# One more block in a vector operation, one operation less per LSTM step

## Chip, cores, metric

One core of one Trainium2 chip runs the kernel. The metric is the device time of the whole program in microseconds, from the first to the last instruction with what lies around it. Before the change the median of three runs is 474.87 us (474.56 to 475.65).

## What is computed

The input is cut to what matters here. An LSTM runs over 128 time steps for 32 sequences, with 128 features in its state; its output goes through a shared two-layer network and through 2 of 8 expert networks, and both are added to the input.

```
def step(carry, xw_t):
    prev_h, prev_c = carry
    a = xw_t + prev_h @ Wh
    i = sigmoid(a[:, :H]); f = sigmoid(a[:, H:2*H]); o = sigmoid(a[:, 2*H:3*H])
    g = tanh(a[:, 3*H:])
    next_c = f * prev_c + i * g
    next_h = o * tanh(next_c)
    return ((next_h, next_c), next_h)
...
normed  = hs * rsqrt(mean(hs*hs) + 1e-8) * norm_weight
shared  = relu(normed @ sw1 + sb1) @ sw2 + sb2
probs   = sigmoid(normed @ router_w.T); top 2 of 8, scores normed to weights
routed  = sum over the 2 experts of weight * (relu(normed @ ew1 + eb1) @ ew2 + eb2)
out     = x + shared + routed
```

## The kernel before, in words

The program is written by hand for five engines, each with its own list of instructions in a fixed order, and semaphores between them. A loop over `s` (the steps of the plan `PLAN`) runs on every engine; the first 128 values of `s` are the steps of the LSTM. Behind the recurrence the plan hangs the other work on steps: groups of four steps (128 rows) are turned and normed (`rows`, `turns_rows`), the router sorts them into tiles of one expert (`route`, in five chunks of 8, 6, 8, 8 and 2 groups), and units of 128 rows go through an expert's two layers (`layer1` at L944 to L949, `layer2` at L962 and L964). After the last step of the LSTM PE goes on with units alone, and at the end rows are gathered by GpSimd (L491), weighted and added on VectorE (L789, L791) and stored.

The state is kept with the features on the partitions, so each gate of a step is a tile of 128 partitions by 32 numbers (`N`). One step goes round four engines' instructions:

- PE multiplies the previous state with the recurrent weights (L878). The state is split into two 16-bit parts, `h_a` and `h_b`; eight matmuls read `h_a` and may begin when it is there, four read `h_b`. They add onto products of `x` that lie in the bank already (L838).
- ScalarE turns all four gates of the step from PSUM by one tanh (L521) into `gates[s % 2]`, whose blocks 0 to 4 are i, f, o, g and the cell state c. A sigmoid is made of the tanh of half the argument, as (tanh + 1) / 2.
- VectorE forms i times g and f times c together in `uv` (L800), adds them into the next cell state (L803), and then scales the o gate into `o_scaled` (L804).
- ScalarE takes the tanh of the cell state (L530).
- VectorE multiplies `o_scaled` with it, once into 16 bits (`h_a`, L808) and once into 32 (`hs`, L809), and takes the difference as `h_b` (L811).

On VectorE the list of a step is L800, L803, L804, L808, L809, L811, then what the plan has put on this step: reductions and splits of the weights in the early steps (L659, L680, L686, L691), a group's norm (L815, L821), copies out of PSUM (L777, L780), the router's operations (L707 to L770). An operation there stands in front of the next step's L800. PE's list has the step's matmuls first, then the group's, then a unit of the expert networks, then the products of `x` for later steps.

Block 4 of `gates` holds the doubled cell state, so that `uv[0] = (i' + 1) g`, `uv[1] = (f' + 1) c`, where i' and f' are the tanh values; `H_SCALE` is 4096.

In the setup GpSimd fills constants in the order `ident` (L435, L436), `b_raw` (L438), `zeros` (L439) and others; the first DMA of the gate bias waits for the fill of `b_raw`, and its landing is waited for at L625.

Of the kernel before, what the change touches and what calls it, by code (L numbers as in the profile page):

```python
# [8 lines left out]
ALU = mybir.AluOpType  # L9
# [4 lines left out]
N = 32  # L14
# [201 lines left out]
def adaln_ffn_kernel(nc, x, cond, Wx, Wh, b, nw, rw, sw1, sb1, sw2, sb2, ew1, eb1, ew2, eb2, out):  # L216
    ctx = ExitStack()
    with ctx:
        def sb(name, shape, dt=F32):
            return ctx.enter_context(nc.sbuf_tensor(name, shape, dt))  # L220
# [4 lines left out]
        def sem(name):  # L225
            return ctx.enter_context(nc.semaphore(name))
# [42 lines left out]
        w1_peak, w1_max, w1_most, w1_top, w1_top_inv = (sb(n, [D, 1]) for n in ("w1_peak", "w1_max", "w1_most", "w1_top", "w1_top_inv"))  # L269
        w1_col, bias_unit, z_unit = (sb(n, [D, 1]) for n in ("w1_col", "bias_unit", "z_unit"))  # L270

        gates = [sb(f"gates{s}", [128, GATES + 1, N]) for s in range(2)]
        uv = sb("uv", [128, 2, N])
        tanh_c = sb("tanh_c", [128, N])
        o_scaled = sb("o_scaled", [128, N])

        square = sb("square", [128, D])
        sum_sq, sum_eps, rms = sb("sum_sq", [128, G]), sb("sum_eps", [128, G]), sb("rms", [128, G])
# [47 lines left out]
        s_w1_hi, s_w1_lo = sem("w1_hi_done"), sem("w1_lo_done")  # L326
        s_bias = sem("gate_bias_step")
        s_part = [sem(f"bias_part{j}") for j in range(len(PARTS))]
        s_gates, s_gates_act, s_uv, s_c, s_tanh_c, s_o, s_ha, s_hs, s_h = (sem(n) for n in (
            "gates_summed", "gates_tanh", "uv_done", "cell_done", "tanh_c_done", "o_scaled_done", "h_a_done", "hs_done", "h_done"))  # L330
        s_misc, s_misc_read = sem("misc_written"), sem("misc_read")
        s_square, s_raw, s_rms, s_eps, s_probs = (sem(n) for n in (
            "squares_summed", "logits_summed", "rms_done", "eps_added", "probs_done"))
# [92 lines left out]
        @block.gpsimd  # L426
        def _(pool):
            count = [0]

            def ordered(ins):  # L430
                count[0] += 1
                ins.then_inc(s_const_step, 1)
                pool.wait_ge(s_const_step, count[0])

            ordered(nc.gpsimd.memset(ident[:, :], 0.0))  # L435
            ordered(nc.gpsimd.affine_select(out=ident[:, :], in_=ident[:, :], compare_op=ALU.not_equal, fill=1.0, base=0,  # L436
                                            pattern=[[-1, 128]], channel_multiplier=1))
            nc.gpsimd.memset(b_raw[:, :, :], 0.0).then_inc(s_consts, 1)  # L438
            nc.gpsimd.memset(zeros[:, :], 0.0).then_inc(s_consts, 1)  # L439
            nc.gpsimd.memset(ones[:, :], 1.0)  # L440
            nc.gpsimd.memset(mask[:, :, :], 0.0)
            nc.gpsimd.memset(eps_rms[:, :], EPS_RMS * D * H_SCALE * H_SCALE / (X_SCALE * X_SCALE))
            nc.gpsimd.memset(minus_half[:, :], -0.5)
            ordered(nc.gpsimd.memset(upper[:, :], 1.0))
            ordered(nc.gpsimd.affine_select(out=upper[:, :], in_=upper[:, :], compare_op=ALU.is_gt, fill=0.0, base=0,
                                            pattern=[[1, 128]], channel_multiplier=-1))
            ordered(nc.gpsimd.memset(before[:, :, :], 1.0))
            ordered(nc.gpsimd.affine_select(out=before[:, :, :], in_=before[:, :, :], compare_op=ALU.is_gt,
                                            fill=0.0, base=0, pattern=[[1, E], [-1, E]], channel_multiplier=0))
            ordered(nc.gpsimd.memset(upto[:, :, :], 128.0))  # L450
            ordered(nc.gpsimd.affine_select(out=upto[:, :, :], in_=upto[:, :, :], compare_op=ALU.is_ge,
                                            fill=0.0, base=0, pattern=[[1, E], [-1, E]], channel_multiplier=0))
            for i in range(MG):
                nc.gpsimd.memset(tile_edge[:, i:i + 1], 128.0 * i)
            for i in range(tile_first.shape[1]):
                nc.gpsimd.memset(tile_first[:, i:i + 1], 128.0 * i)
            for i in range(QU):
                last = nc.gpsimd.memset(place_value[:, i:i + 1], 8.0 ** i)
            last.then_inc(s_consts, 1)

            for s in range(PLAN.end):
                g = turns_rows(s)
                if g is not None:
                    if g == 0:
                        pool.wait_ge(s_consts, 3)
                    pool.wait_ge(s_square, g + 1)
                    nc.gpsimd.tensor_tensor(sum_eps[:, g:g + 1], sum_sq[:, g:g + 1], eps_rms[:, :], ALU.add).then_inc(s_eps, 1)  # L467
                    pool.wait_ge(s_eps, g + 1)
                    nc.gpsimd.tensor_tensor(rms[:, g:g + 1], sum_eps[:, g:g + 1], minus_half[:, :], ALU.pow).then_inc(s_rms, 1)
                for g in range(G):  # L470
                    if PLAN.scatter[g] == s:
                        c = chunk_of(g)
                        j = g - first_group(c)
                        if j == 0:
                            pool.wait_ge(s_place, c + 1)
                            pool.wait_ge(s_zeroed[c], 16)
                        pool.wait_ge(s_misc_read, MISC.of("rows", g) + 1)
                        for w in range(2):
                            pool.indirect_dma_start(x_sorted[c][:, :], bass.IndirectOffsetOnAxis(place[c][:, w, j:j + 1], 0),  # L479
                                                    x_row[:, g, :, :].rearrange("p k d -> p (k d)"), None).then_inc(s_scatter[c], 16)  # L480
                if s in PLAN.gather:
                    g = PLAN.gather[s]
                    c = chunk_of(g)
                    j = g - first_group(c)
                    if j == 0:
                        done = max(q.r for q in PLAN.routed if q.chunk == c) + 1
                        for i in range(EO_SLOTS):
                            pool.wait_ge(s_eo_out[i], 16 * PLAN.stores_before(i, done))
                    wait(pool, s_final, g - G_SLOTS + 1)
                    for w in range(2):  # L490
                        pool.indirect_dma_start(got[g % G_SLOTS][:, w, :], None, eo_sorted[c][:, :],  # L491
                                                bass.IndirectOffsetOnAxis(place[c][:, w, j:j + 1], 0)).then_inc(s_got[g % G_SLOTS], 16)
# [81 lines left out]
        def _(dve):  # L574
# [218 lines left out]
            for s in range(PLAN.end):  # L793
                now, nxt = gates[s % 2], gates[(s + 1) % 2]
                if has_step(s):
                    dve.wait_ge(s_gates_act, s + 1)
                    if s == 0:
                        dve.wait_ge(s_zero_c, 1)
                    wait(dve, s_c, s)
                    nc.vector.scalar_tensor_tensor(uv[:, :, :], now[:, 0:2, :], 1.0, now[:, 3:5, :], ALU.add, ALU.mult).then_inc(s_uv, 1)  # L800
                    dve.wait_ge(s_uv, s + 1)

                    nc.vector.scalar_tensor_tensor(nxt[:, GATES, :], uv[:, 1, :], 0.5, uv[:, 0, :], ALU.mult, ALU.add).then_inc(s_c, 1)  # L803
                    nc.vector.tensor_scalar(o_scaled[:, :], now[:, 2, :], 1.0, H_SCALE / 2, ALU.add, ALU.mult).then_inc(s_o, 1)  # L804
                    dve.wait_ge(s_tanh_c, s + 1)
                    dve.wait_ge(s_o, s + 1)
                    cols = step_cols(s)
                    nc.vector.tensor_tensor(h_a[:, cols], o_scaled[:, :], tanh_c[:, :], ALU.mult).then_inc(s_ha, 1)  # L808
                    nc.vector.tensor_tensor(hs[:, cols], o_scaled[:, :], tanh_c[:, :], ALU.mult).then_inc(s_hs, 1)  # L809
                    dve.wait_ge(s_hs, s + 1)  # L810
                    nc.vector.tensor_tensor(h_b[:, cols], hs[:, cols], h_a[:, cols], ALU.subtract).then_inc(s_h, 1)  # L811
                g = turns_rows(s)
                if g is not None:
                    dve.wait_ge(s_square, g + 1)
                    nc.vector.tensor_reduce(raw_logits[:, g, :], misc_ps[:, D:D + 3 * E].rearrange("p (k e) -> p e k", k=3),  # L815
                                            AX.X, ALU.add).then_inc(s_raw, 1)
                prepare(s)
                g = turns_rows(s - 1)
                if g is not None:
                    dve.wait_ge(s_hi, g + 1)  # L820
                    nc.vector.scalar_tensor_tensor(x_row[:, g, 1, :], misc_ps[:, 0:D], rms[:, g:g + 1], x_row[:, g, 0, :],  # L821
                                                   ALU.mult, ALU.subtract).then_inc(s_misc_read, 1)
                if s in PLAN.out_at:
                    take_eo(PLAN.out_at[s])
                for c in range(NC):
                    route(c, s)
                if s in PLAN.final:
                    final(PLAN.final[s])
# [191 lines left out]
```

## Time and profile before

| | |
|---|---|
| median of three runs | 474.87 us |
| profiled execution, its own time | 475.01 us |
| its span, first to last instruction | 473.3 us |
| PE matmul busy | 399.7 us, 84% of the span, 4870 instructions |
| VectorE busy | 239.7 us, 51%, 1136 instructions |
| ScalarE busy | 206.1 us, 44%, 582 instructions |
| GpSimd busy | 154.6 us, 33%, 246 instructions |
| mean granted TensorE clock | 0.931 |
| chain of work that ended last | PE 70%, VectorE 14%, ScalarE 7%, issue 6% |

The profiled execution is one run; what is summed from its rows is set against its own 475.01 us, which lies 0.14 us above the median. Its span leaves out 1.7 us around the first and the last instruction. Busy time is the sum over the whole run, and the stages differ much, so the prediction reads them apart.

### The profile page before, as it was taken

What the parts mean: (1) busy time and instruction counts of PE and PEld (TensorE: products, weight loads), DVE (VectorE), ACT (ScalarE), POOL (GpSimd) and SP (SyncE); (2) the same over time, 40 slices, a digit from 0 to 9 for tenths busy, and PEclk for the clock granted to TensorE, in tenths of its full rate; (3) what the DMA queues carried; (4) which work ended last, traced back from release to release, by engine and by line L of the source; (5) the groups of instructions that cost most, each with busy time, mean ns of one, the idle gap of its engine ahead of it and who ended that gap; (6) DMA issues with size and microseconds to landing.
All of it is one profiled execution on the core that took longest, in us unless ns stands there. A gap on an engine that the chain in (4) does not pass through costs nothing.

```text
span 473.3 us, 14213 instructions
## 1 busy us (share of the span) xinstructions
PE 399.7 (84%) x4870; PEld 351.4 (74%) x4870; DVE 239.7 (51%) x1136; ACT 206.1 (44%) x582; POOL 154.6 (33%) x246
## 2 busy tenths in 40 slices
PE   3766686559669999999999999999999999999950
PEld 3544475349448889999987999988878998888840
DVE  5686866684553764455677444664863132001231
ACT  2334766544334455455544455545533332322310
POOL 5000100016610055006701655710057772001751
PEclk9999998558758999999999999999999999999985
DMA  5562360491041235123431323243134446122331
GB/s 176 191 180 87 95 186 1 119 244 47 34 102 24 38 85 103 46 64 80 99 73 40 114 81 85 58 102 46 42 97 117 112 97 135 40 68 64 90 107 28
DMA packets 83707, 42.50 MB, mean 90 GB/s; under 512 B 37779, under 2 KB 80183, under 8 KB 83642
## 3 DMA queue, kind: packets, MB, share of 16 engines
q1 hardware_dynamic: 79258, 32.68, 27.9%
q0 software_dynamic: 4096, 8.40, 6.2%
q8 instruction: 45, 0.74, 0.7%
q10 hardware_dynamic: 288, 0.52, 0.3%
q14 instruction: 20, 0.16, 0.1%
HBM read 11.63 MB, written 21.36 MB: 70 GB/s over the span
## 4 chain that ended last, share of the span: by engine, by line
PE 70%; DVE 14%; ACT 7%; issue 6%; DMA 1%; POOL 1%; POOLq 0%; DVEq 0%; ACTq 0%
PE eo_ps L964 26%; PE gate_ps L878 8%; PE z_ps L947 7%; PE z_ps L944 7%; PE z_ps L949 6%; PE z_ps L948 6%; PE gate_ps L838 4%; ACT gates L521 3%; PE eo_ps L962 3%; DVE uv L800 2%; ACT tanh_c L530 2%; DVE gates L803 2%; DVE h_a L808 2%; PE gate_ps L834 1%; PE misc_ps L892 1%
## 5 line engine op out<-in xcount | busy, mean ns | idle before, releaser
L964 PE MATMUL eo_ps<-w,h 128*128 (+1 forms) x1048 | 148.6, 285 | 0.0
L964 PEld LDWEIGHTS eo_ps<-w,h 128*128 128x128 f32 x1048 | 127.5, 192 | 2.4 <-issue 0.2
L516 ACT ACTIVATE h<-z_ps,z_unit 128x512 f32<-128x512 f32 x131 | 89.6, 684 | 82.4 <-PE z_ps L949 78.5
L947 PE MATMUL z_ps<-x_parts,w 128*128 128x128 f16 x524 | 101.1, 224 | 0.1
L949 PE MATMUL z_ps<-x_parts,w 128*128 128x128 f16 x524 | 101.2, 223 | 0.0
L948 PE MATMUL z_ps<-x_parts,w 128*128 128x128 f16 x524 | 100.2, 222 | 0.0
L521 ACT ACTIVATE gates<-gate_ps,unit 128x128 f32<-128x128 f32 x128 | 47.0, 367 | 88.8 <-PE gate_ps L878 83.0
L491 POOL DMA_INDIRECT got<-eo_sorted,place x64 | 61.3, 957 | 67.3 <-DMA eo_sorted<-eo_sb 45.5
L878 PEld LDWEIGHTS gate_ps<-h_a,wh_parts 128*128 128x128 f16 x1016 | 42.2, 100 | 51.1 <-DVE h_a L808 49.0
L479 POOL DMA_INDIRECT x_sorted<-x_row,place x64 | 62.7, 980 | 52.5 <-DVE place L758 35.2
L878 PE MATMUL gate_ps<-h_a,wh_parts 128*128 128x32 f16 x1016 | 47.1, 181 | 37.6 <-DVE h_a L808 37.6
L800 DVE SCALAR_TENSOR_TENSOR uv<-gates 128x64 f32<-128x64 f32 x128 | 28.8, 225 | 93.7 <-ACT gates L521 92.7
L467 POOL TENSOR_TENSOR sum_eps<-sum_sq,eps_rms 128x1 f32<-128x1 f32 x32 | 6.4, 199 | 185.6 <-ACT square L527 185.5
L838 PE MATMUL gate_ps<-x_t,wx 128*128 128x128 f32 x256 | 63.6, 340 | 0.0
L948 PEld LDWEIGHTS z_ps<-x_parts,w 128*128 (+1 forms) x524 | 52.4, 100 | 14.4 <-issue 1.6
L530 ACT ACTIVATE tanh_c<-gates 128x32 f32<-128x32 f32 x128 | 29.4, 229 | 70.7 <-DVE gates L803 70.4
L944 PE MATMUL z_ps<-picks,bias 96*128 96x512 bf16 x131 | 51.2, 391 | 6.8 <-issue 6.8
L947 PEld LDWEIGHTS z_ps<-x_parts,w 128*128 (+1 forms) x524 | 51.7, 99 | 3.2 <-issue 0.3
L838 PEld LDWEIGHTS gate_ps<-x_t,wx 128*128 128x128 f32 x256 | 51.7, 239 | 1.8
L949 PEld LDWEIGHTS z_ps<-x_parts,w 128*128 (+1 forms) x524 | 51.7, 99 | 1.5
L780 DVE COPY eo_sb<-eo_ps 128x512 f32<-128x512 f32 (+1 forms) x26 | 17.2, 660 | 57.6 <-PE eo_ps L964 57.6
L808 DVE TENSOR_TENSOR h_a<-o_scaled,tanh_c 128x32 f16<-128x32 f32 x128 | 24.8, 193 | 25.6 <-ACT tanh_c L530 24.2
(152 smaller groups left out, 488.7 us busy)
## 6 DMA issues: line engine op xcount, KB each, us to landing
eo_sorted<-eo_sb SPq DMA_DIRECT2D x21, 256.0 KB, 2.4
x_sorted<-zeros SPq DMA_DIRECT2D x3, 1472.0 KB, 7.8
x_all<-in_x_dram SPq DMA_DIRECT2D x32, 64.0 KB
w_raw<-in_L_ffn_ew_dram SPq DMA_DIRECT2D x2, 1024.0 KB, 7.7
w<-in_L_ffn_ew_dram SPq DMA_DIRECT2D x4, 512.0 KB, 7.2
x_rows<-x_row SPq DMA_DIRECT2D x8, 256.0 KB, 2.8
out_dram<-x_all SPq DMA_DIRECT2D x32, 64.0 KB
x_sorted<-zeros SPq DMA_DIRECT2D x1, 1216.0 KB, 11.4
```

The lines of the kernel that those rows point to most:

```text
L479: pool.indirect_dma_start(x_sorted[c][:, :], bass.IndirectOffsetOnAxis(place[c][:, w, j:j + 1], 0), x_row[:, g, :, :].rearrange("p k d -> ...
L491: pool.indirect_dma_start(got[g % G_SLOTS][:, w, :], None, eo_sorted[c][:, :], bass.IndirectOffsetOnAxis(place[c][:, w, j:j + 1], 0)).then ...
L516: nc.scalar.activation(h[u % H_SLOTS][:, :], z_ps[u % Z_SLOTS][:, :], ACT.Relu, scale=z_unit[:, 0:1]).then_inc(s_relu, 1)
L521: nc.scalar.activation(gates[s % 2][:, 0:GATES, :], gate_ps[(s // GS) % 2][:, :].rearrange("p (g t n) -> p g t n", g=GATES, n=N)[:, :, s % ...
L530: nc.scalar.activation(tanh_c[:, :], gates[(s + 1) % 2][:, GATES, :], ACT.Tanh, scale=0.5).then_inc(s_tanh_c, 1)
L838: nc.tensor.matmul(gate_ps[g % 2][:, k * 128:(k + 1) * 128], wx[:, k * D:(k + 1) * D], x_t[g % 2][:, :], start=False, stop=False, skip_gro ...
L878: last = nc.tensor.matmul(bank[:, c0:c0 + N], wh_parts[:, w, k * D:(k + 1) * D], state[:, cols], start=False, stop=(s % GS == GS - 1), ski ...
L944: nc.tensor.matmul(z[:, :], bias[:, e, :], picks[:, :, :].rearrange("p k c -> p (k c)"), start=True, stop=False, skip_group_check=True)
L947: nc.tensor.matmul(out_k, w1[:, 0, k, e, :], parts[:, 0, cols], start=False, stop=False, skip_group_check=True)
L948: nc.tensor.matmul(out_k, w1[:, 0, k, e, :], parts[:, 1, cols], start=False, stop=False, skip_group_check=True)
L949: last = nc.tensor.matmul(out_k, w1[:, 1, k, e, :], parts[:, 0, cols], start=False, stop=(k == KT - 1), skip_group_check=True)
L964: last = nc.tensor.matmul(eo, h[u % H_SLOTS][:, k * 128:(k + 1) * 128], w2[:, k, e, :], start=False, stop=(k == KT - 1), skip_group_check= ...
```

## The change

The operation that forms `uv` takes a third block. `gates` gets a sixth block, filled once with the constant 2048 (`H_SCALE / 2`) by two fills on GpSimd at the very start of its list; with it, `uv[2] = (o' + 1) * 2048`, which is what `o_scaled` held. The operation L804, its tile and its semaphore go; `h_a` and `hs` read `uv[2]`. The order of everything else is as before on every engine. Lines of the changed kernel are one higher up to the operation of `uv` (L801) and one lower behind the removed line.

```diff
-        gates = [sb(f"gates{s}", [128, GATES + 1, N]) for s in range(2)]
-        uv = sb("uv", [128, 2, N])
+        gates = [sb(f"gates{s}", [128, GATES + 2, N]) for s in range(2)]
+        uv = sb("uv", [128, 3, N])
         tanh_c = sb("tanh_c", [128, N])
-        o_scaled = sb("o_scaled", [128, N])
...
+            for i in range(2):
+                nc.gpsimd.memset(gates[i][:, GATES + 1, :], H_SCALE / 2)
             ordered(nc.gpsimd.memset(ident[:, :], 0.0))
...
-                    nc.vector.scalar_tensor_tensor(uv[:, :, :], now[:, 0:2, :], 1.0, now[:, 3:5, :], ALU.add, ALU.mult).then_inc(s_uv, 1)
+                    nc.vector.scalar_tensor_tensor(uv[:, :, :], now[:, 0:3, :], 1.0, now[:, 3:6, :], ALU.add, ALU.mult).then_inc(s_uv, 1)
                     dve.wait_ge(s_uv, s + 1)
 
                     nc.vector.scalar_tensor_tensor(nxt[:, GATES, :], uv[:, 1, :], 0.5, uv[:, 0, :], ALU.mult, ALU.add).then_inc(s_c, 1)
-                    nc.vector.tensor_scalar(o_scaled[:, :], now[:, 2, :], 1.0, H_SCALE / 2, ALU.add, ALU.mult).then_inc(s_o, 1)
                     dve.wait_ge(s_tanh_c, s + 1)
-                    dve.wait_ge(s_o, s + 1)
                     cols = step_cols(s)
-                    nc.vector.tensor_tensor(h_a[:, cols], o_scaled[:, :], tanh_c[:, :], ALU.mult).then_inc(s_ha, 1)
-                    nc.vector.tensor_tensor(hs[:, cols], o_scaled[:, :], tanh_c[:, :], ALU.mult).then_inc(s_hs, 1)
+                    nc.vector.tensor_tensor(h_a[:, cols], uv[:, 2, :], tanh_c[:, :], ALU.mult).then_inc(s_ha, 1)
+                    nc.vector.tensor_tensor(hs[:, cols], uv[:, 2, :], tanh_c[:, :], ALU.mult).then_inc(s_hs, 1)
```

## Rows read from the trace of the kernel before

**Rows 1.** Page, part 2: granted clock of PE in 40 slices of 11.8 us, in tenths
```profile
PEclk9999998558758999999999999999999999999985
```
**Rows 2.** Windows: us, PE busy (count), PEld, DVE, ACT, POOL, PE clock, DMA share, GB/s
```profile
12.70:54.00 41.30, 26.86 (x291) 20.00 (x290) 30.10 (x152) 18.50 (x67) 3.04 (x8) 1.00 0.44 130
...
139.90:347.00 207.10, 200.93 (x2740) 184.16 (x2741) 118.66 (x594) 104.80 (x309) 68.23 (x92) 0.99 0.30 69
```
**Rows 3.** Waits of PE, whole run: total us, times, longest
```profile
PE gate_ps L878 <- DVE h_a L808: 37.6, 44, 2.4
...
PE misc_ps L901 <- DVE offset L751: 1.8, 2, 1.1
...
PE z_ps L993 <- DVE w_most L664: 1.0, 1, 1.0
...
PE misc_ps L908 <- DVE x_row L821: 0.7, 1, 0.7
```
**Rows 4.** Timeline of one step: start us, duration us, engine, line, operation
```profile
33.46 0.37 ACT L521 ACTIVATE gates<-gate_ps,unit 128x128 f32<-128x128 f32 x1 [0.49 <-PE gate_ps L878]
...
33.86 0.23 DVE L800 SCALAR_TENSOR_TENSOR uv<-gates 128x64 f32<-128x64 f32 x1
34.12 0.19 DVE L803 SCALAR_TENSOR_TENSOR gates<-uv 128x32 f32<-128x32 f32 x1
34.23 0.17 DVE L804 TENSOR_SCALAR o_scaled<-gates 128x32 f32<-128x32 f32 x1
34.35 0.23 ACT L530 ACTIVATE tanh_c<-gates 128x32 f32<-128x32 f32 x1 [0.52 <-DVE gates L803]
34.61 0.19 DVE L808 TENSOR_TENSOR h_a<-o_scaled,tanh_c 128x32 f16<-128x32 f32 x1 [0.20 <-ACT tanh_c L530]
...
35.51 0.37 ACT L521 ACTIVATE gates<-gate_ps,unit 128x128 f32<-128x128 f32 x1 [0.94 <-PE gate_ps L878]
```
**Rows 5.** VectorE's groups by shape: busy us, mean ns, idle before
```profile
L800 DVE SCALAR_TENSOR_TENSOR uv<-gates 128x64 f32<-128x64 f32 x128 | 28.8, 225 | 93.7 <-ACT gates L521 92.7
L808 DVE TENSOR_TENSOR h_a<-o_scaled,tanh_c 128x32 f16<-128x32 f32 x128 | 24.8, 193 | 25.6 <-ACT tanh_c L530 24.2 <-DVE o_scaled L804 0.4
...
L789 DVE SCALAR_TENSOR_TENSOR x_all<-got,share,x_all 128x128 f32<-128x128 f32 x32 | 11.2, 350 | 21.2 <-DMA got<-eo_sorted,place 20.9 <-issue 0.2
...
L754 DVE TENSOR_TENSOR picked<-chosen,offset 128x128 f32<-128x128 f32 x3 | 0.9, 291 | 0.1
```
**Rows 6.** Waits of VectorE: us in total, times, longest
```profile
DVE h_a L808 <- ACT tanh_c L530: 24.2, 118, 0.5
```
**Rows 7.** GpSimd and VectorE in the setup, from the timeline
```profile
1.24 0.29 POOL L436 TENSOR_SCALAR_AFFINE_SELECT ident<-ident 128x128 f32<-128x128 f32 x1 [0.24 <-POOL ident L435]
...
4.20 0.15 DVE L592 TENSOR_TENSOR pick_sum<-ident 96x4 f32<-96x4 f32 x1
...
5.57 0.15 POOL L450 MEMSET upto<- 128x64 f32 x1
```
**Rows 8.** The tile o_scaled, all 128: min/median/max ns
```profile
L804 DVE TENSOR_SCALAR o_scaled<-gates x128: 168/174/420, 13.6 to 347.4; 128x32 f32<-128x32 f32 x128
```
**Rows 9.** Windows of 2 us around the falls and rises of the clock
```profile
78.00:80.00 2.00, 0.39 (x5) 0.20 (x3) 1.76 (x7) 0.88 (x4) 0.00 (x0) 1.00 0.01 4
...
108.00:110.00 2.00, 1.92 (x18) 1.53 (x16) 1.09 (x7) 0.97 (x5) 1.10 (x3) 0.50 0.10 33
...
112.00:114.00 2.00, 2.00 (x35) 1.88 (x34) 0.94 (x6) 1.07 (x4) 1.44 (x2) 1.00 0.10 33
...
122.00:124.00 2.00, 0.91 (x14) 0.66 (x14) 1.23 (x8) 1.04 (x4) 1.39 (x3) 1.00 0.17 61
...
142.00:144.00 2.00, 2.00 (x24) 1.75 (x22) 0.00 (x0) 1.01 (x2) 0.00 (x0) 0.50 0.00 0
```
**Rows 10.** Timeline of ScalarE, one step in a low stretch of the clock
```profile
131.50 0.37 ACT L521 ACTIVATE gates<-gate_ps,unit 128x128 f32<-128x128 f32 x1 [0.49 <-PE gate_ps L878]
...
133.55 0.37 ACT L521 ACTIVATE gates<-gate_ps,unit 128x128 f32<-128x128 f32 x1 [0.94 <-PE gate_ps L878]
```

More of the change, by code:

```diff
@@ L328, in adaln_ffn_kernel @@
         s_part = [sem(f"bias_part{j}") for j in range(len(PARTS))]
-        s_gates, s_gates_act, s_uv, s_c, s_tanh_c, s_o, s_ha, s_hs, s_h = (sem(n) for n in (
-            "gates_summed", "gates_tanh", "uv_done", "cell_done", "tanh_c_done", "o_scaled_done", "h_a_done", "hs_done", "h_done"))
+        s_gates, s_gates_act, s_uv, s_c, s_tanh_c, s_ha, s_hs, s_h = (sem(n) for n in (
+            "gates_summed", "gates_tanh", "uv_done", "cell_done", "tanh_c_done", "h_a_done", "hs_done", "h_done"))
         s_misc, s_misc_read = sem("misc_written"), sem("misc_read")
```

## The prediction

> **What bounds the kernel now.** I read the page's slices first, for TensorE's clock: it is full for 70 us, falls twice by 150 us, and is full again until the tail [rows 1]. Then the windows, for how much of a stage PE works: from 12.7 to 54 us PE works 26.86 of 41.3 us, from 139.9 to 347 us it works 200.93 of 207.1 [rows 2]. So there are two regimes, and the change touches the LSTM's steps in both. In the second PE has a unit of the expert networks to do in each step and is itself the bound; the recurrence waits for PE, and a step that is ready some tens of nanoseconds later is not noticed.
>
> The table of waits tells in how many steps the opposite holds. PE stood still 44 times, 37.6 us in all, until VectorE had written `h_a` [rows 3]. That makes 44 steps of 128 in which the round trip sets the pace. Four more stops of PE hang on VectorE operations that stand behind the step's own ones in VectorE's list (`w1_most`, `x_row`, and `offset` twice) [rows 3]. 48 stops in all.
>
> Then one such step in order of time [rows 4]. The next step's gates start 2.05 us after this one's (33.46 to 35.51). The reader is to see who follows whom: gates end at 33.83, `uv` starts at 33.86; `uv` ends at 34.09, the cell state starts at 34.12; that ends at 34.31, tanh starts at 34.35; that ends at 34.58, `h_a` starts at 34.61. Each link follows the one before by some 0.03 us. `o_scaled` is in none of them: it starts 0.11 us behind the cell state, runs 0.17 us and is over at 34.40, when the tanh has run for 0.05 us. VectorE is then idle for 0.20 us, and the row names the tanh as what ended it.
>
> **The change part by part.**
>
> *The removed operation (L804).* It costs VectorE 0.17 us a step, and its cover is the tanh with its handover, which the cell state's end starts and which takes 0.30 us to `h_a`'s start. All the idle time that `o_scaled` ended before `h_a` is 0.4 us, against 24.2 us that the tanh ended [rows 5], in 118 of 128 steps [rows 6]. The gain on the path is 0, at most 0.4 us if that idle time lay in steps in which PE waits. I take 0. If the cover were gone (a tanh shorter by 0.18 us) the removal would gain; nothing here shortens it. The second wait in front of `h_a` goes as well. The links with one wait and those with two take the same 0.03 us [rows 4], so that is 0 too.
>
> *The longer operation (L800).* It goes from 64 to 96 numbers a partition, and the cell state waits for the whole of it, though it reads only the first two blocks. An operation on two tensors takes 193 ns at 32 numbers (L808) and `uv` itself 225 ns at 64 [rows 5]: 32 to 33 ns for 32 more. From 64 to 128 the rows give 66 ns for a product of two tensors (225 to 291, if L800's time is taken for the 64) and 125 ns for the form that also reads a column (350) [rows 5], so 33 or 63 ns for each 32. I take 33, since two of the three differences say so and L800 reads no column: 258 ns. The bounds are 33 and 63.
>
> It lies between the gates and the cell state, so all of it is on the round trip. In the 44 steps and at the four other stops it moves PE's next start: 48 x 33 ns = 1.6 us; at 63 ns it would be 3.0 us. In the other 80 or so steps it is covered by PE's unit and costs 0; it would cost if the unit were gone.
>
> *What is late next.* PE's work in the steps behind a stop is as long as before, so a delay is handed on. DMAs of sorted rows, GpSimd's scatters and the router's operations hang on the same steps and move with them. In steps where VectorE was still busy with the router when the gates came, it does 33 ns more before `h_a`, and the 0.17 us that it no longer does lay in a wait for the tanh. So VectorE gets nothing back there either.
>
> *The two fills on GpSimd.* They stand ahead of `ident`. A fill of 64 numbers takes 0.15 us [rows 7], so two of 32 take 0.1 to 0.3 us. `ident` is ready at 1.53 us and VectorE's first use starts at 4.20 [rows 7]: 2.7 us of cover. The fill of `b_raw` and the DMAs behind it move by the same 0.3 us at most; I give that 0, with 0.3 as its upper bound, if the bias landed just in time.
>
> *Sum.* 0 + 1.6 + 0 = 1.6 us. Against the profiled execution this is 475.01 + 1.6 = 476.6; against the median of 474.87 it is **476.5 us**, 0.34% more. About 0.2%, or 0.95 us, is what a measurement of this kernel can tell from no change.
>
> **A rule weighed.** The tile's rows show `o_scaled` at 174 ns in the middle and 420 ns at most [rows 8], so something holds it up now and then. The Trainium skill, SBUF — State Buffer, "Who interferes with whom", says that a VectorE operation in a mode that uses both ports and a GpSimd operation shut each other out, and that an operation with two inputs in SBUF contends only with GpSimd operations that read SBUF. By that rule the change takes 128 chances of such a stall away, and the sum would be 1.2 us instead of 1.6.
>
> **The rivals.**
>
> 1. *Faster: a VectorE operation less is worth its own slot.* If `h_a` could not start before `o_scaled` had left the engine, each removal would free the 0.11 us by which the next operation follows. Its place is between the cell state and `h_a`, its price 44 x 0.11 = 4.8 us, and the net is 1.6 - 4.8 = -3.2 us: 471.7 us. It decides from the point at which `o_scaled` ends later than the tanh. For it: VectorE is busy 51% of the time and more in the early stage (30.10 of 41.3 us [rows 2]). Against it: 0.18 us between the two ends in [rows 4], and 118 waits for the tanh [rows 6]. Chance 0.05. The Trainium skill, VectorE: DVE Perf Modes, "Rules for kernel authors", advises to minimize the count of operations in a chain; that is this rival.
>
> 2. *Nothing to see: the delay is swallowed.* PE's stops could overlap with something that does not move, such as a transfer that lands at its own time, or a stop may be shorter than 33 ns. Or the second low stretch of the clock shrinks. PE has units again from 139.9 us on, and the slice from 142 us, at 8 tenths [rows 1], has the low clock for some 3 to 4 us; so PE worked 5 us at 24 matmuls in 2 us instead of 35 [rows 9], and they would be 3.4. That gives 1.6 us back, and 474.9. Against it: a longer round trip leaves PE idler, not busier, and nearly all that PE does follows the steps. The time is 474.9 to 475.8; chance 0.17.
>
> 3. *Slower by much: the clock.* The granted clock fell to 0.50 (1.2 GHz) near 80 us, behind 2 us in which PE worked 0.39, and near 124 us, behind 2 us in which it worked 0.91 [rows 9]. A longer round trip makes PE idler by 1.6%. It was back at full by 112 us. If the first low stretch reached 7 us further, over the units that follow, they would be done at 18 to 24 matmuls in 2 us, not 35 [rows 9], so by the mean of 21 they would take 11.7 us: 4.7 more, 481.2 us. Against it: a step that waits takes 2.05 us at the low clock (131.50 to 133.55) as at the full one [rows 4, 10], so the pattern of work barely moves. Chance 0.10.
>
> 4. *Slower: the longer operation costs 63 ns for its 32 numbers.* 48 x 63 ns = 3.0 us, 477.9 us. Chance 0.05.
>
> **How the numbers follow.** The forecast keeps 0.63. It gives 476.5 us; its own spread is 475.6 to 477.3, from the number of stops (44 to 48), 0.4 us that the removal may give, 0.3 us that the fills may cost, and three runs that lay 1.1 us apart. The range is to hold eight in ten. It takes in rival 4 and the upper part of rival 2, and leaves out the clock, rival 1 and the rest of rival 2: 475.1 to 478.1 us. Faster by over 0.2% (under 473.9) is rival 1: 0.05. Within 0.2% (to 475.8) is rival 2 and the lower edge of the forecast: 0.17 + 0.04 = 0.21. Slower by over 0.2% is the rest, 0.59 + 0.10 + 0.05 = 0.74.
>
> **What would show it.** In the changed kernel's profile `uv` should stand at about 258 ns, and the start of the cell state 33 ns later behind `uv`'s start; the idle time of VectorE before `h_a` should grow from 0.20 to about 0.30 us, for the empty slot of `o_scaled`; steps in which PE waits should take 2.08 us where they took 2.05. Steps in which PE does not wait should keep their length, and the stops of PE should be as many. The busy time of VectorE should fall by 128 x (174 - 33) ns = 18 us [rows 5, 8], to some 222, and the time should rise all the same. The forecast is wrong if steps that wait take no longer, if `uv` is far from 258 ns, or if the low stretches of the clock begin or end elsewhere by more than the shift of the steps.

## The result and the profile after

The changed kernel takes 476.76 us (median of 20 runs, 475.45 to 478.11), the kernel before in the same comparison 475.00 us (20 runs, 474.05 to 476.22). The ratio is 1.0035, with a 95% interval from 1.0024 to 1.0045: 1.7 us slower (1.1 to 2.1). 476.5 us had been forecast.

The page of the changed kernel, its head with the busy times and the granted clock in 40 slices, and two of its groups (busy us, mean ns, idle before):

```profile
span 475.5 us, 13959 instructions
...
PE 400.5 (84%) x4870; PEld 352.1 (74%) x4870; DVE 230.8 (49%) x1008; ACT 205.3 (43%) x582; POOL 154.7 (33%) x248
...
PEclk9999999557758999999999999999999999999985
...
L877 PE MATMUL gate_ps<-h_a,wh_parts 128*128 128x32 f16 x1016 | 47.0, 181 | 38.9 <-DVE h_a L807 38.8
L801 DVE SCALAR_TENSOR_TENSOR uv<-gates 128x96 f32<-128x96 f32 x128 | 33.0, 258 | 93.0 <-ACT gates L522 92.1
```

VectorE has 128 operations and 8.9 us less to do (239.7 before), and the run is longer. What was freed became idle time of VectorE in front of `h_a`. `uv` takes 258 ns, where it took 225 [rows 5]. PE's busy time is the same within 0.8 us. The low stretches of the clock lie in the same slices as before [rows 1], with digits that differ by at most one.

The step that [rows 4] show, in the timeline of the changed kernel (VectorE and ScalarE):

```profile
33.61 0.37 ACT L522 ACTIVATE gates<-gate_ps,unit 128x128 f32<-128x128 f32 x1 [0.49 <-PE gate_ps L877]
...
34.01 0.26 DVE L801 SCALAR_TENSOR_TENSOR uv<-gates 128x96 f32<-128x96 f32 x1
34.30 0.19 DVE L804 SCALAR_TENSOR_TENSOR gates<-uv 128x32 f32<-128x32 f32 x1
34.53 0.23 ACT L531 ACTIVATE tanh_c<-gates 128x32 f32<-128x32 f32 x1 [0.55 <-DVE gates L804]
34.79 0.19 DVE L807 TENSOR_TENSOR h_a<-uv,tanh_c 128x32 f16<-128x32 f32 x1 [0.30 <-ACT tanh_c L531]
...
35.70 0.37 ACT L522 ACTIVATE gates<-gate_ps,unit 128x128 f32<-128x128 f32 x1 [0.94 <-PE gate_ps L877]
```

The cell state starts 0.29 us behind the start of `uv` (0.26 before), VectorE's idle time in front of `h_a` has grown from 0.20 to 0.30 us by the slot of the operation that went, and the next gates start 2.09 us after these (2.05 before).

PE's waits over the whole run: total us, times, longest. They answer to [rows 3].

```profile
PE gate_ps L877 <- DVE h_a L807: 38.8, 44, 2.5
PE z_ps L943 <- issue: 7.1, 20, 1.2
...
PE misc_ps L900 <- DVE offset L752: 2.0, 2, 1.1
```

The stops for `h_a` are 44 as before, and 1.2 us longer in sum. ScalarE's rows for the gates of steps 0, 54 and 127 divide the LSTM in two. Before the change they are

```profile
12.84 0.37 ACT L521 ACTIVATE gates<-gate_ps,unit 128x128 f32<-128x128 f32 x1 [4.33 <-PE gate_ps L864]
...
139.70 0.37 ACT L521 ACTIVATE gates<-gate_ps,unit 128x128 f32<-128x128 f32 x1 [0.49 <-PE gate_ps L878]
...
346.29 0.37 ACT L521 ACTIVATE gates<-gate_ps,unit 128x128 f32<-128x128 f32 x1 [0.88 <-PE gate_ps L878]
```

and in the changed kernel

```profile
12.66 0.37 ACT L522 ACTIVATE gates<-gate_ps,unit 128x128 f32<-128x128 f32 x1 [3.94 <-PE gate_ps L863]
...
141.38 0.37 ACT L522 ACTIVATE gates<-gate_ps,unit 128x128 f32<-128x128 f32 x1 [0.49 <-PE gate_ps L877]
...
348.27 0.37 ACT L522 ACTIVATE gates<-gate_ps,unit 128x128 f32<-128x128 f32 x1 [0.79 <-PE gate_ps L877]
```

So the first 54 steps took 128.72 us for 126.86, 1.9 us more, and the last 73 took 206.89 for 206.59, 0.3 us more. Two steps of the first half make single jumps that do not come from `uv`: step 15 is 0.2 us shorter and step 24 is 0.5 us longer (both are taken up below). Without them 1.6 us are left, in 46 steps that are each some 33 ns longer.

### The profile page after: what moved, and what is told of

It is laid out like the page before. It is cut to its first block, busy times and chain, and to the rows that moved or that the text cites. A ratio compares the mean times of both kernels' runs of the same rounds, so it can differ in the third digit from the quotient of the medians.

```text
span 475.5 us, 13959 instructions
## 1 busy us (share of the span) xinstructions
PE 400.5 (84%) x4870; PEld 352.1 (74%) x4870; DVE 230.8 (49%) x1008; ACT 205.3 (43%) x582; POOL 154.7 (33%) x248
## 3 DMA queue, kind: packets, MB, share of 16 engines
q0 software_dynamic: 4096, 8.40, 6.2%
## 4 chain that ended last, share of the span: by engine, by line
PE 70%; DVE 13%; ACT 7%; issue 6%; POOL 1%; DMA 1%; POOLq 0%; SPq 0%; DVEq 0%; ACTq 0%
PE eo_ps L963 25%; PE gate_ps L877 8%; PE z_ps L946 7%; PE z_ps L943 7%; PE z_ps L948 6%; PE z_ps L947 6%; PE gate_ps L837 4%; ACT gates L522 3%; DVE uv L801 3%; PE eo_ps L961 3%; ACT tanh_c L531 2%; DVE gates L804 2%; DVE h_a L807 2%; PE gate_ps L833 1%; PE misc_ps L891 1%
## 5 line engine op out<-in xcount | busy, mean ns | idle before, releaser
L946 PE MATMUL z_ps<-x_parts,w 128*128 128x128 f16 x524 | 101.7, 224 | 0.1
L948 PE MATMUL z_ps<-x_parts,w 128*128 128x128 f16 x524 | 101.5, 224 | 0.0
L801 DVE SCALAR_TENSOR_TENSOR uv<-gates 128x96 f32<-128x96 f32 x128 | 33.0, 258 | 93.0 <-ACT gates L522 92.1
L946 PEld LDWEIGHTS z_ps<-x_parts,w 128*128 (+1 forms) x524 | 51.8, 99 | 3.6 <-issue 0.3
L948 PEld LDWEIGHTS z_ps<-x_parts,w 128*128 (+1 forms) x524 | 51.8, 99 | 1.5
L807 DVE TENSOR_TENSOR h_a<-uv,tanh_c 128x32 f16<-128x32 f32 x128 | 24.7, 193 | 37.8 <-ACT tanh_c L531 37.5
```

Source lines behind the costliest of these rows:

```text
L801: nc.vector.scalar_tensor_tensor(uv[:, :, :], now[:, 0:3, :], 1.0, now[:, 3:6, :], ALU.add, ALU.mult).then_inc(s_uv, 1)
L946: nc.tensor.matmul(out_k, w1[:, 0, k, e, :], parts[:, 0, cols], start=False, stop=False, skip_group_check=True)
L948: last = nc.tensor.matmul(out_k, w1[:, 1, k, e, :], parts[:, 0, cols], start=False, stop=(k == KT - 1), skip_group_check=True)
```

## The experiments

Each ran 5 to 12 times, beside the kernel before, so its ratio is against that. Lines are those of the kernel named.

**Does the removed operation count?** The changed kernel with the operation put back:

```diff
                     nc.vector.scalar_tensor_tensor(nxt[:, GATES, :], uv[:, 1, :], 0.5, uv[:, 0, :], ALU.mult, ALU.add).then_inc(s_c, 1)
+                    nc.vector.tensor_scalar(o_scaled[:, :], now[:, 2, :], 1.0, H_SCALE / 2, ALU.add, ALU.mult).then_inc(s_o, 1)
                     dve.wait_ge(s_tanh_c, s + 1)
+                    dve.wait_ge(s_o, s + 1)
```

> The changed kernel with the o gate's operation put back beside the three-block one (its result is written and not read; h_a still waits for it). Theory (only the round trip's own links count): the operation lies under the tanh, so this is as slow as the changed kernel, 1.7 us above the kernel before (1.0035). Rival (a VectorE operation costs its slot of 0.11 us in each of 44 steps that wait): 1.7 + 4.8 = 6.5 us above. Profile: h_a follows the tanh by 0.03 us either way by the theory.

477.12 us, ratio 1.0036 (1.0020 to 1.0051), against 1.0035 (1.0024 to 1.0045) without it. The operation comes at no cost that these intervals can tell; the rival's 6.5 us are out. From the other side, the kernel before without the operation:

```diff
-                    nc.vector.tensor_scalar(o_scaled[:, :], now[:, 2, :], 1.0, H_SCALE / 2, ALU.add, ALU.mult).then_inc(s_o, 1)
-                    dve.wait_ge(s_o, s + 1)
...
-                    nc.vector.tensor_tensor(h_a[:, cols], o_scaled[:, :], tanh_c[:, :], ALU.mult).then_inc(s_ha, 1)
+                    nc.vector.tensor_tensor(h_a[:, cols], now[:, 2, :], tanh_c[:, :], ALU.mult).then_inc(s_ha, 1)
```

> The kernel before without the o gate's operation and without the wider one: h_a and hs read the o gate's tanh as it is, so the o gate's shift and scaling are left out of the computation. Theory: 0 against the kernel before (within 0.4 us, less where the few long o_scaled operations held h_a up). Rival of the slot: 4.8 us faster (0.990).

474.38 us, ratio 0.9981 (0.9969 to 0.9993): 0.9 us faster (0.3 to 1.5), not 4.8. The middle of that is above the 0.4 us that were allowed for, its lower end is not. This kernel's numbers differ, and with them the router's tiles, so I made one that drops the operation and still computes the whole: the scale of the state is 2 instead of 4096, which makes `H_SCALE / 2` one, and `(o' + 1)` goes into the products.

```diff
-H_SCALE = 2.0 ** 12
+H_SCALE = 2.0
...
-                    nc.vector.tensor_tensor(h_a[:, cols], o_scaled[:, :], tanh_c[:, :], ALU.mult).then_inc(s_ha, 1)
+                    nc.vector.scalar_tensor_tensor(h_a[:, cols], now[:, 2, :], 1.0, tanh_c[:, :], ALU.add, ALU.mult).then_inc(s_ha, 1)
```

> The o gate's operation gone and nothing put in its place on the path: h_a and hs are formed as (o' + 1) times the tanh, and the scale of the state is 2 where it was 4096, so uv keeps two blocks. Theory: as the kernel before within 0.4 us (the operation lay under the tanh, and both forms take 192 to 193 ns at 32 numbers). Rival 1, from the run without the o gate's operation (0.9981): 0.9 us faster, because that operation does cost something in the later steps. Rival 2 (its slot): 4.8 us faster.

474.70 us, ratio 0.9989 (0.9980 to 0.9998). Of the kernels that compute the whole it has the lowest ratio, 0.5 us (0.1 to 1.0) below the kernel before; the last run of this section, which keeps the operation, has 0.9991 and is not told from it. Two of its groups:

```profile
L799 DVE SCALAR_TENSOR_TENSOR uv<-gates 128x64 f32<-128x64 f32 x128 | 28.7, 224 | 94.2 <-ACT gates L520 93.4
...
L805 DVE SCALAR_TENSOR_TENSOR h_a<-gates,tanh_c 128x32 f16<-128x32 f32 x128 | 24.6, 192 | 37.8 <-ACT tanh_c L529 37.8
```

`h_a` takes 192 ns in the fused form (193 before), so the o gate's factor is had for nothing there. What the half microsecond is was not isolated. One part can be read in step 15 of the kernel before, in which PE waits for `h_a`:

```profile
45.85 0.23 ACT L530 ACTIVATE tanh_c<-gates 128x32 f32<-128x32 f32 x1 [0.57 <-DVE gates L803]
...
46.37 0.19 DVE L808 TENSOR_TENSOR h_a<-o_scaled,tanh_c 128x32 f16<-128x32 f32 x1 [0.46 <-ACT tanh_c L530]
```

`h_a` starts 0.29 us behind the tanh there and not 0.03, though `o_scaled` took its usual 0.17. The four profiled kernels that have this operation once all show it. Those without it do not, and their step 15 is 0.1 to 0.2 us shorter; but neither do the two below that have more such operations, so the cause is open. The table of waits puts this delay down to the tanh, so the 0.4 us of the prediction do not hold it. Another candidate is an `o_scaled` that starts while GpSimd's operation for a gather runs and is over only at the end of that:

```profile
217.30 0.96 POOL L491 DMA_INDIRECT got<-eo_sorted,place  x1 [0.30 <-issue]
...
217.84 0.42 DVE L804 TENSOR_SCALAR o_scaled<-gates 128x32 f32<-128x32 f32 x1
...
218.37 0.19 DVE L808 TENSOR_TENSOR h_a<-o_scaled,tanh_c 128x32 f16<-128x32 f32 x1
```

Here `h_a` is 0.18 us behind the tanh (which ended at 218.19) instead of 0.03. Three steps of the 128 look like this (81, 97 and 109; in 97 GpSimd's operation is a scatter), and PE did not wait for this one.

**Where does the cover end?** Spare operations of the same kind ahead of `o_scaled` in the kernel before:

```diff
+                    for i in range(1):
+                        nc.vector.tensor_scalar(o_spare[i][:, :], now[:, 2, :], 1.0, H_SCALE / 2, ALU.add, ALU.mult)
                     nc.vector.tensor_scalar(o_scaled[:, :], now[:, 2, :], 1.0, H_SCALE / 2, ALU.add, ALU.mult).then_inc(s_o, 1)
```

> The kernel before with one more o gate operation ahead of o_scaled (into a spare tile that nothing reads). o_scaled then ends 0.11 us later, still 0.06 us ahead of the tanh. Theory: the cover holds, 0 against the kernel before (under 0.4 us). Rival (an operation costs its slot): 4.8 us above.

476.32 us, ratio 1.0011 (0.9996 to 1.0025): nothing that can be told from the kernel before, at most 1.2 us. With `range(3)`:

> The kernel before with three more such operations. o_scaled then ends 0.33 us later, 0.16 us behind the tanh. Theory: the cover is used up and h_a starts some 0.15 us later in each of the 46 to 48 stops, 7 us above the kernel before (1.015); VectorE's idle time before h_a is then ended by o_scaled. Rival of the slot: 3 x 4.8 = 14.5 us above.

486.51 us, ratio 1.0234 (1.0215 to 1.0254): 11.1 us, between the 7 expected and the rival's 14.5. VectorE and the tanh in its timeline, the latter from ScalarE's rows of the same window:

```profile
33.52 0.19 DVE L804 SCALAR_TENSOR_TENSOR gates<-uv 128x32 f32<-128x32 f32 x1
33.63 0.34 DVE L806 TENSOR_SCALAR o_spare<-gates 128x32 f32<-128x32 f32 x3
33.89 0.17 DVE L807 TENSOR_SCALAR o_scaled<-gates 128x32 f32<-128x32 f32 x1
34.17 0.19 DVE L811 TENSOR_TENSOR h_a<-o_scaled,tanh_c 128x32 f16<-128x32 f32 x1
...
33.75 0.23 ACT L531 ACTIVATE tanh_c<-gates 128x32 f32<-128x32 f32 x1 [0.52 <-DVE gates L804]
```

The tanh ends at 33.98 and `h_a` starts 0.19 us behind it, where it was 0.03: 0.16 us a step, as expected. So the step's own delay was sized right and 48 of them make 7.7 us; the other 3.4 us needed another place. In the profile the first 54 steps took 6.8 us more than before the change and the last 73 took 5.3, where the theory had next to nothing. The next run has the same kind of excess.

**How does the time go with the operation's length?** Six blocks instead of three, the last three read by nobody:

```diff
-nc.vector.scalar_tensor_tensor(uv[:, :, :], now[:, 0:3, :], 1.0, now[:, 3:6, :], ALU.add, ALU.mult).then_inc(s_uv, 1)
+nc.vector.scalar_tensor_tensor(uv[:, :, :], now[:, 0:6, :], 1.0, now[:, 3:9, :], ALU.add, ALU.mult).then_inc(s_uv, 1)
```

> The changed kernel with six blocks in the operation (128x192) where it has three; the last three blocks are not read. Theory: 33 ns for each block beyond two, so the operation takes 225 + 4 x 33 = 357 ns, and 48 stops x 132 ns = 6.3 us above the kernel before (1.0133), a little less if steps turn from waiting to not waiting. Rival (the 1.7 us came from the two fills or from the clock, not from the operation's length): as the changed kernel, 1.7 us above.

484.60 us, ratio 1.0191 (1.0173 to 1.0209): 9.1 us, more than the 6.3 expected and five times the changed kernel's. The operation itself is as long as expected:

```profile
L801 DVE SCALAR_TENSOR_TENSOR uv<-gates 128x192 f32<-128x192 f32 x128 | 45.8, 358 | 86.6 <-ACT gates L522 85.9
```

The groups now give 225, 258 and 358 ns at 64, 96 and 192 numbers: 33 ns for each 32. The Trainium skill, VectorE: DVE Perf Modes, "The TRN2 errata", has (N + 151) / 0.96 for a two-tensor addition in 32 bits, which gives 224, 257 and 357 ns as an estimate. By that rule, the trace agrees within 1 ns, for this form too.

In its profile steps 0 to 53 took 4.7 us more than before the change, and the later ones 4.1. About half a microsecond of the latter is the clock's, in a low stretch that no other profiled kernel has there:

```profile
257.00:259.00 2.00, 2.00 (x21) 1.51 (x21) 0.94 (x6) 0.37 (x1) 0.00 (x0) 0.50 0.40 91
```

**In which steps?** `n` blocks, with `n = 6 if s < 54 else 3` and the reverse:

```diff
+                    n = 6 if s < 54 else 3
+                    nc.vector.scalar_tensor_tensor(uv[:, 0:n, :], now[:, 0:n, :], 1.0, now[:, 3:3 + n, :], ALU.add, ALU.mult).then_inc(s_uv, 1)
```

> Six blocks in steps 0 to 53 (where nearly all waits of PE for h_a lie), three in steps 54 to 127. Theory: nearly all of what six blocks cost everywhere: 46 stops x 132 ns and two in the later steps x 33 ns, 6.1 us above the kernel before (1.013). Rival (the longer operation costs in all 128 steps alike, 1.7 / 128 = 13 ns a block and step): 54 x 53 + 74 x 13 ns = 3.8 us above.

482.44 us, ratio 1.0146 (1.0127 to 1.0166): 6.9 us, 0.8 above the theory's 6.1 and far from the rival's 3.8. In the profile 5.1 us of it lie in the first 54 steps and 1.3 in the later ones. In the first 54 the steps that waited give 6.5 us, or 49 times 132 ns, and three single steps (15, 24 and 40) take 1.4 us back.

> Three blocks in steps 0 to 53, six in steps 54 to 127. Theory: as the changed kernel and 0.1 us a block for the two late stops, 1.7 to 2.1 us above the kernel before (1.004): in the late steps the extra 99 ns lie under PE's units. Rival (costs in all steps alike): 54 x 13 + 74 x 53 ns = 4.6 us above.

479.67 us, ratio 1.0096 (1.0077 to 1.0115): 4.6 us. This is the rival's number, not the theory's; so the late steps are not covered as the prediction had it. Both together read: a block is worth far more per step in the early half, and something in the late half. ScalarE's gates of steps 54 and 127 in this run, to be set against 141.38 and 348.27 of the changed kernel:

```profile
140.20 0.37 ACT L522 ACTIVATE gates<-gate_ps,unit 128x128 f32<-128x128 f32 x1 [0.49 <-PE gate_ps L878]
...
349.81 0.37 ACT L522 ACTIVATE gates<-gate_ps,unit 128x128 f32<-128x128 f32 x1 [0.79 <-PE gate_ps L878]
```

209.61 us against 206.89: 99 ns more in each of the 74 late steps cost 2.7 us, or as much as 27 steps that pass it on, where the prediction knew of two or three. (Step 55 alone is 0.3 us shorter in this run, because the clock rose earlier; the other steps make 3.0.)

**What passes it on?** PE's timeline in step 70, first the changed kernel, then the one with six blocks late:

```profile
188.29 0.25 PE L877 MATMUL gate_ps<-h_b,wh_parts 128*128 128x32 f16 x4
188.89 0.39 PE L943 MATMUL z_ps<-picks,bias 96*128 96x512 bf16 x1 [0.34 <-issue]
...
189.39 0.22 PE L948 MATMUL z_ps<-x_parts,w 128*128 128x128 f16 x1
189.53 0.23 PE L946 MATMUL z_ps<-x_parts,w 128*128 128x128 f16 x1
```

```profile
187.33 0.25 PE L878 MATMUL gate_ps<-h_b,wh_parts 128*128 128x32 f16 x4
188.03 0.39 PE L944 MATMUL z_ps<-picks,bias 96*128 96x512 bf16 x1 [0.45 <-issue]
```

The gap between the step's last matmul and the unit's first has grown from 0.34 to 0.45 us, and no engine ends it: "issue". By the kernel's list it is TensorE's own sequencer, which loads a number from `experts` and computes the addresses of an expert's weights from it (`expert_of`), behind the waits for `h_a` and `h_b` that stand ahead of that in the list. To test that I fixed the experts when the program is built, in the changed kernel, with six blocks late, and in the kernel before. These three leave out the router's choice of the experts: the units use weights that it did not pick.

```diff
-                return nc.tensor.snap((packed[q.i] >> (3 * j)) & 7)
+                return (q.i + j) % E
...
-                        packed[q.i] = nc.tensor.value_load(experts[0:1, q.word:q.word + 1], min_val=0, max_val=8 ** QU - 1)
```

> The changed kernel with the expert of each unit fixed when the program is built, so the units read weights of experts that the router did not choose, and TensorE's sequencer loads no number and computes no address. It is a base for the next run; against the kernel before it may be some us faster, as PE's gaps before the units (7.1 us ended by issue) go.

451.04 us, ratio 0.9487 (0.9475 to 0.9499): 24 us under the kernel before, and so some 26 under the changed kernel, from which it differs by the experts alone. 1636 instructions went (13959 to 12323). PE's waits in it:

```profile
PE gate_ps L877 <- DVE h_a L807: 39.3, 45, 2.5
...
PE misc_ps L900 <- DVE offset L752: 2.5, 3, 1.1
```

The stops by issue before the units (7.1 us, 20 times) are no longer among the waits of the whole run, save one of 0.2 us. They explain under a third of that; the rest are delays too short to show as a stop, like the one between L948 and L946 above (0.14 us where the others follow in 0.06).

> As the run before it (experts fixed), with six blocks in steps 54 to 127. New theory: in the late steps the h_a and h_b waits stand in TensorE's sequencer ahead of the address operations of the next unit, so a later h_b delays these, and they delay the unit; without them the extra 99 ns cost 0.1 us for each late step that waits for h_a, under 0.8 us above the run with three blocks (where the same edit cost 2.6 us with the addresses computed). Rival (relu stands behind the later tanh in ScalarE's list, and PE waits for relu; or VectorE's own later work is late): again 2.6 us above the run with three blocks.

452.95 us, ratio 0.9534 (0.9516 to 0.9552): 1.9 us above the run with three blocks by the medians. Steps 54 and 127, first of three blocks, then of six late:

```profile
140.85 0.37 ACT L522 ACTIVATE gates<-gate_ps,unit 128x128 f32<-128x128 f32 x1 [0.49 <-PE gate_ps L877]
...
333.87 0.37 ACT L522 ACTIVATE gates<-gate_ps,unit 128x128 f32<-128x128 f32 x1 [0.61 <-PE gate_ps L877]
```

```profile
140.88 0.37 ACT L522 ACTIVATE gates<-gate_ps,unit 128x128 f32<-128x128 f32 x1 [0.49 <-PE gate_ps L878]
...
335.49 0.37 ACT L522 ACTIVATE gates<-gate_ps,unit 128x128 f32<-128x128 f32 x1 [0.61 <-PE gate_ps L878]
```

193.02 against 194.61 us: 1.6 us remain of the 2.7. So the new theory's "under 0.8" fell, and so did its rival's 2.6. Step by step the two traces differ in only eleven of the late steps (60, 61, 63, 91 to 93, 95, 114 and 123 to 125), by 0.06 to 0.3 us, and in every other by at most 0.03 us. In all eleven VectorE starts `uv` 0.3 to 2.0 us behind the end of the gates, where it otherwise follows them in 0.03: the router's operations stand ahead of it. With the addresses computed, the same eleven steps gave 1.0 us, and 18 others (68, 70, 74, 76, 85, 97, 101, 112 and more) were 0.05 to 0.2 us longer; with the other small differences they make 2.0 us (step 55 left out), of which the fixed experts leave nothing. So between 1.0 and 1.6 us lie where the router keeps VectorE busy, and between 1.1 and 2.0 hang on what fixed experts take away. That part of the rival which has relu wait behind the later tanh is out, as those 18 steps would show it still. The split is read from one profile of each. Fixed experts take away the loading of the number and the address operations together, and no run separates the two.

> The kernel before, experts fixed in the same way. Theory: the changed kernel with fixed experts is 1.4 to 1.6 us above this one (46 to 48 stops x 33 ns, and nothing in the later steps).

449.27 us, ratio 0.9451 (0.9432 to 0.9469). The change costs 451.04 - 449.27 = 1.8 us there, as with addresses computed. The 1.4 to 1.6 expected is within what these medians tell (five runs each, 0.7 and 2.6 us apart). In the two profiles the steps from 54 on take 193.02 and 193.06 us, so nothing there, as the theory had it; the first 54 take 1.1 us more, and 1.0 us more passes behind step 127, where `uv` no longer runs. This run is also what the choice of experts at run time is to be measured by, since it differs from the kernel before by that alone: 475.11 - 449.27 = 25.8 us.

**The fills.** The kernel before with the two fills alone:

```diff
+            for i in range(2):
+                nc.gpsimd.memset(gates[i][:, GATES + 1, :], H_SCALE / 2)
             ordered(nc.gpsimd.memset(ident[:, :], 0.0))
```

> The kernel before with only the two fills on GpSimd at the start (gates has the sixth block, nothing reads it). Theory: 0 to 0.3 us above the kernel before. Rival (the fills made the 1.7 us): 1.7 us above.

475.19 us, ratio 0.9991 (0.9979 to 1.0004): no cost, as the theory had it, and the rival's 1.7 us are out.

## Why the prediction came out as it did

- **The operation removed, 0.** Right for what decides: with it or without it the changed kernel is as fast (1.0036, 1.0035), one more of its kind does not show, and three more do, by 0.16 us a step, from the point where `o_scaled` ends later than the tanh. The size may have a small miss: two kernels without it are 0.5 and 0.9 us faster than the kernel before, where at most 0.4 was allowed; both intervals reach below 0.4.
- **The operation made longer, 33 ns.** Right: 258 ns, and 358 at six blocks. The bound of 63 ns fell.
- **48 stops.** This is the term whose count was wrong in the late half. The early steps pass on what they get (1.6 us at 33 ns and 6.5 us at 132 ns, without the single jumps). In the late half this step of the prediction failed: "In the other 80 or so steps it is covered by PE's unit and costs 0". 99 ns more cost 2.7 us there. The waits of PE for `h_a` are the wrong list there. A step where VectorE is late with the router passes the delay on through VectorE's queue, and a step with a new unit passes it on through what TensorE's sequencer has to do for an expert chosen at run time, which stands behind the wait for `h_b`. At 33 ns the late half came to only 0.3 us in the profile. The step that failed is therefore small in this sum, and some luck is in it: what the late steps add and what the removal gives back have opposite signs, and the prediction had both at nothing. Against the folded kernel, which has no such operation and two blocks, the third block costs 1.0035 / 0.9989, or some 2.2 us.
- **"VectorE gets nothing back" in the router's steps.** It gets nothing back, and it pays 33 ns more there; that cost was left out of the sum.
- **The signs.** Late steps in which PE does not wait were to keep their length; in the profile some of them moved by up to 0.13 us, either way. `uv` at 258 ns, 0.30 us of idle time before `h_a`, 44 stops and 2.09 us for a step of 2.05 came as forecast. The fall of VectorE's busy time did not: 18 us were forecast, to some 222, and it fell by 8.9 us, to 230.8. The forecast took 174 ns away for each `o_scaled`; but it starts while the cell state's operation still runs [rows 4], and time in which both run counts once. The folded kernel, which only lacks it, is 13.3 us less busy (226.4 for 239.7), 104 ns for each.
- **The fills, 0.** Right (0.9991).
- **The clock.** The pattern stayed, as forecast, at 33 ns. At 132 ns the low stretch (1.2 GHz) around step 54 ends a little later in the plan. Step 54 begins at 144.80 us in the kernel with six blocks early and at 141.38 in the changed kernel, so their windows are set 3.4 us apart. First six blocks early, then the changed kernel:

```profile
144.00:148.00 4.00, 2.65 (x27) 2.30 (x28) 1.58 (x9) 1.01 (x5) 0.00 (x0) 0.50 0.15 34
148.00:152.00 4.00, 4.00 (x46) 3.59 (x46) 0.94 (x5) 2.02 (x5) 0.00 (x0) 0.66 0.01 4
```

```profile
140.60:144.60 4.00, 2.67 (x27) 2.32 (x28) 1.56 (x9) 1.01 (x5) 0.00 (x0) 0.50 0.29 65
144.60:148.60 4.00, 4.00 (x55) 3.46 (x55) 0.94 (x5) 2.23 (x6) 0.00 (x0) 0.80 0.02 4
```

  The first windows hold the same 27 matmuls. In the second PE starts 46 for 55; with 35 in 2 us at the full clock [rows 9] that is 0.5 us of work, and steps 54 and 55 together took 7.53 us for 6.99. Against the kernel before (7.21) it is 0.3 us, so this covers less than half of the 0.8 us by which that run lay above its expectation. In the runs with six blocks everywhere and with three more operations the two steps took 7.44 and 7.64 us. It is a reading, not a test.
- **The rule weighed.** Its 1.2 us and the 1.6 of the sum are both within the measured 1.1 to 2.1, so the total does not tell them apart. The long `o_scaled` operations beside GpSimd's work are there, as the rows of step 81 show, but their price was not isolated.
- **The rivals.** The one that paid for each VectorE operation by its slot is out by four runs. The Trainium skill's advice to minimize the count of operations in a chain (VectorE: DVE Perf Modes, "Rules for kernel authors") speaks of chained operations. This one stood beside the chain (1.0036 with it, 1.0035 without it), and the edit made a link of the chain longer to be rid of it.

## What to carry to other kernels

Before two operations of one engine are merged, ask which of them a waiting engine needs first. Here an operation under another engine's latency was free until it ended later than that, and 32 more numbers in a link of the recurrence cost 33 ns in each step that waits for it. If an operation has to go, put its arithmetic into one that already follows the wait, where it costs nothing (`h_a` at 192 ns with or without the addition).

An engine that is busy for 97% of a stage [rows 2] can still pass a delay on: look at what its sequencer has to do behind a wait before the next long work, and at the engines in the loop that are late for another reason.

## What was not expected

Experts chosen at run time cost 25.8 us of 475 (ratio 0.9451 for the kernel before with fixed experts), in gaps of 0.3 us and more before units and of under 0.1 us between their matmuls. PE is shown as busy through most of that (399.7 us against 378.9), since a matmul's row runs 0.22 us while the next can follow in 0.06.

Two runs whose steps 0 to 53 are the same differ by 1.5 us by then: the changed kernel needs 128.72 us for them, the one with six blocks late 127.24 (12.96 to 140.20). The difference is two jumps, 0.9 us in step 24 and 0.5 us in step 40, and the traces point to the clock in both. Step 40 as a whole, first the changed kernel, then six blocks late (the mean granted clock stands before the last two numbers):

```profile
109.34:113.65 4.31, 4.27 (x41) 3.79 (x42) 1.03 (x6) 1.60 (x5) 2.92 (x5) 0.69 0.09 30
```

```profile
108.67:112.47 3.80, 3.75 (x41) 3.28 (x42) 1.03 (x6) 1.60 (x5) 2.42 (x5) 0.79 0.08 28
```

The same 41 matmuls took 0.5 us longer where the clock came back to full later. In step 24 the granted clock reads 1.00 in both, but the unit's matmuls run as in a low stretch in the changed kernel, until 67.5 us, and as at the full clock in the other:

```profile
66.35 0.31 PE L946 MATMUL z_ps<-x_parts,w 128*128 128x128 f16 x1
...
66.46 0.31 PE L947 MATMUL z_ps<-x_parts,w 128*128 128x128 f16 x1
```

```profile
66.33 0.22 PE L947 MATMUL z_ps<-x_parts,w 128*128 128x128 f16 x1
...
66.39 0.22 PE L948 MATMUL z_ps<-x_parts,w 128*128 128x128 f16 x1
```

Together the two jumps are nearly as large as the effect studied, and the 20 runs lie 2.7 us apart, so a single pair of profiles could not have shown a change of 1.7 us in the total. Whether the same jumps spread the 20 runs is not shown, as only one of them has a trace.
